# A recurrent layer, attention and four experts on one core: work moved from VectorE to GpSimd and ScalarE, and the order of some steps changed

## The chip, the core and the metric

The kernel runs on one core of a Trainium2 chip. The core has TensorE (PE, matrix products into PSUM; PEld is its weight load), VectorE (DVE), ScalarE (ACT) and GpSimd (POOL), and SyncE (SP), which here only issues transfers. Each works through its own list of instructions in order and meets the others at semaphores. The metric is the device time of one execution in microseconds, here a median of three runs.

## The reference

```python
xn = layernorm(x)                                   # x: 2 x 2048 x 256
s  = rwkv7(xn, ...)                                 # the recurrent layer, 4 heads of 64
g  = silu(ffn(xn, ...))                             # attention with 16 heads of 16, then 4 experts
out = x + s * g

# rwkv7, for each token t of each head (S is 64 x 64):
#   r, k, v, w, a, g: products of xn mixed with the token before it
S = S * decay[t] + (S @ -kk[t])[:, None] * (kk[t] * a[t]) + v[t][:, None] * k[t]
y[t] = S @ r[t]
y = (y - mean(y)) / sqrt(var(y) + eps) * ln_w + ln_b        # per head
s = ((y + sum(r * k * r_k) * v) * g) @ W_o

# ffn: q and k are normalised per head; causal softmax; then
xf = rms(xn + ao) * n2_w
wts = top 2 of 4 of softmax(xf @ gate_w.T), renormalised
ffn = xn + ao + wts0 * gelu(xf @ e0_up) @ e0_down + wts1 * (silu(xf @ e1_w1) * (xf @ e1_w2)) @ e1_down
              + wts2 * (four layers with gelu) + wts3 * (three layers with gelu)
```

## The kernel before

Three phases follow one another, each with its own instruction lists on the five engines.

The **recurrent phase** walks over the sequence in 16 tiles of 128 tokens of both batches. A tile is two chunks of 64 tokens. In a chunk the recurrence is not run token by token: with the features of the chunk (`ari`: the decayed kk and r; `bT`, `kT`: the undecayed b and k), TensorE makes all products within a chunk (`L446`; 8 pairs of heads and chunks, each 448 columns), VectorE multiplies them by masks into `am` (L888), and then a triangular 64x64 matrix per pair is inverted by doubling: a base (`inv` and its transpose `invT`: the identity plus the blocks of size 2; function `base`, L876 to L881) and five levels. A level is a product with `am` (PE, L458), a masked copy `zz` (DVE, L898), two products with `zz` (PE, L458) and two additions into `inv` and `invT` (DVE, L903 and L904). Then the two chunks follow (PE, L490): a right side `g_sb`, `u_sb = inv g_sb`, the new state (DVE, L922 and L924) and the output `y`.

These steps of tile t are the function `back`. Between them `back` calls `give_way()`, at each of 19 places in a tile (slots 0 to 18): there every engine runs the next piece, up to its next `yield`, of two other functions, `tail` of tile t-1 (group norm of y, gate, projection with W_o) and `front` of tile t+1 (layer norm, the token mixes, all projections, the features). So one turn holds three tiles at different stages, and the number of a `yield` says into which gap of `back` a piece falls, on each engine for itself. The jobs of `front` share four PSUM banks; the table `JOBS` says which engine empties each: A for ScalarE, V for VectorE.

`front` also makes q and k of the attention, scales them (L827) and cuts them on VectorE into three bf16 parts, which SyncE stores: high part (L835), remainder (L837), middle part (L841), low part (L843). GpSimd has nothing to do in this phase.

The **attention phase** in the middle is not touched by the change.

The **expert phase** walks over 16 tiles of 128 tokens of both batches. Each fp32 operand is held as a high and a low part, and a product takes three passes (L1736). `normalise(t)` makes xf of the next tile, `cut_xf(t)` its high part (L1915) and low part (L1917) on VectorE, and TensorE's first stage of the next tile waits for the low part. `shift_logits` is a chain of seven small VectorE instructions on the router's logits.

## Time and profile before

| | |
|---|---|
| median of three runs | 2550.2 us (2545.11 to 2552.43) |
| the profiled execution | 2549.82 us, of which its span 2548.1 us |
| busy: PE, PEld | 2361.6 us (93%), 1697.3 us (67%) |
| busy: DVE, ACT, POOL | 1925.7 us (76%), 1282.8 us (50%), 222.1 us (9%) |
| granted clock of TensorE, mean | 0.976 of full speed |

The span is from the first to the last instruction. The phases can be told apart in the page's row of 40 slices by GpSimd, which is idle up to the attention phase (its first instruction after the start is at 1014.70 us), and by the weight loads, which fill the span again from about 1885 us, in the expert phase. A busy share is an average over a phase; what bounds a stage is read from the waits within it. Matmuls are pipelined, so a busy TensorE is not one at its peak.

### The profile page before, as it was taken

To read this page: it belongs to the slowest core of one execution; us is meant where nothing else is said; L and a number is where in the kernel's file an instruction comes from. 1 tells how busy PE (TensorE), PEld (TensorE's weight loads), DVE (VectorE), ACT (ScalarE), POOL (GpSimd) and SP (SyncE) were. 2 spreads that over 40 slices of the span, in tenths; PEclk is the share of its full clock that TensorE was granted. 3 is DMA by queue.
4 is the path that set the end of the run, shared out by engine and by line. 5 is a ranking of instruction groups with operands and counts; after the bars stand their busy time and mean duration, and the time that the engine had idled before them with its cause. 6 is when DMAs were issued, how large, how long until landed. Compare 5 with 4: busy or idle time off the path is not lost. (4 is left out here: it accounts for less than half of the span.)

```text
span 2548.1 us, 68575 instructions
## 1 busy us (share of the span) xinstructions
PE 2361.6 (93%) x27552; PEld 1697.3 (67%) x27552; DVE 1925.7 (76%) x3888; ACT 1282.8 (50%) x1940; POOL 222.1 (9%) x376
## 2 busy tenths in 40 slices
PE   5999999999999995899999999999999999999998
PEld 4777777777777775233333334333359999999998
DVE  6778777878878783698888888889846665756665
ACT  3333343343333331256666676676665555555554
POOL 0000000000000000221011111110351000000000
PEclk9999999999999998599999999999999999999999
DMA  2000010000001100122011111120121101010100
GB/s 81 15 23 23 23 31 23 23 23 23 23 23 27 26 23 19 47 69 67 26 47 49 35 54 37 36 63 6 61 82 34 35 27 38 24 40 22 41 21 29
DMA packets 144242, 90.24 MB, mean 35 GB/s; under 512 B 74688, under 2 KB 136768, under 8 KB 143872
## 3 DMA queue, kind: packets, MB, share of 16 engines
q1 hardware_dynamic: 141008, 79.92, 11.1%
q0 software_dynamic: 1840, 6.03, 0.7%
q8 instruction: 186, 3.05, 0.5%
q10 hardware_dynamic: 1152, 0.79, 0.1%
q14 instruction: 56, 0.46, 0.1%
HBM read 57.02 MB, written 29.36 MB: 34 GB/s over the span
## 5 line engine op out<-in xcount | busy, mean ns | idle before, releaser
L1407 DVE TENSOR_REDUCE a_mx<-ps 128x1 f32<-128x512 f32 (+3 forms) x1152 | 689.1, 655 | 110.6 <-PE ps L1240 56.4
L1383 ACT ACTIVATE a_pt<-ps 128x1024 f32<-128x1024 f32 (+3 forms) x640 | 539.9, 896 | 313.7 <-PE ps L1258 313.3
L1279 PE MATMUL ps<-a_pt,a_v_st 128*32 128x512 f32 (+3 forms) x2560 | 304.8, 548 | 1.1 <-POOL a_pt L1193 1.0
L2018 DVE TENSOR_TENSOR e_h_lo<-v_all,e_h_hi 128x512 fp32r<-128x512 f32 x208 | 146.9, 707 | 182.9 <-ACT e_h_hi L1865 180.0
L1258 PE MATMUL ps<-arena 64*128 64x512 bf16 (+7 forms) x1280 | 198.8, 355 | 18.3 <-ACT a_pt L1383 9.7
L1235 PE MATMUL ps<-arena 64*128 64x512 bf16 (+3 forms) x640 | 199.1, 369 | 16.7 <-DMA arena<-q_scratch 11.0
L1258 PE MATMUL ps<-a_qa,a_ka 64*128 64x512 bf16 (+7 forms) x1280 | 186.6, 349 | 15.9 <-ACT a_pt L1383 10.1
L1863 ACT ACTIVATE v_all<-ps 128x512 f32<-128x512 f32 x176 | 105.3, 598 | 176.8 <-PE ps L1736 174.8
L1235 PE MATMUL ps<-a_ka,a_qa 64*128 64x512 bf16 (+3 forms) x640 | 186.2, 350 | 2.4 <-DVE a_mx L1407 1.1
L1235 PEld LDWEIGHTS ps<-arena 64*128 64x128 bf16 x640 | 58.6, 96 | 161.0 <-DVE a_mx L1407 129.3
L1193 POOL TENSOR_SCALAR_AFFINE_SELECT a_pt<-a_pt 128x256 f32<-128x256 f32 x256 | 103.2, 409 | 695.3 <-ACT a_pt L1383 693.0
L1235 PEld LDWEIGHTS ps<-a_ka,a_qa 64*128 64x128 bf16 x640 | 57.5, 94 | 144.0 <-DVE a_mx L1407 124.3
L1240 PE MATMUL ps<-a_masks 64*128 64x128 bf16 x1024 | 121.5, 221 | 0.0
L458 PE MATMUL r_ps<-r_inv,r_am 64*64 64x64 f32 x2560 | 92.5, 222 | 28.7 <-DVE r_inv L880 24.2
L458 PEld LDWEIGHTS r_ps<-r_inv,r_am 64*64 64x64 f32 x2560 | 82.5, 135 | 52.6 <-issue 52.6
L1865 ACT ACTIVATE e_h_hi<-v_all 128x512 fp32r<-128x512 f32 x176 | 111.2, 632 | 5.6
L1258 PEld LDWEIGHTS ps<-a_qa,a_ka 64*128 64x128 bf16 (+1 forms) x1280 | 64.8, 94 | 70.2 <-ACT a_pt L1383 32.9
L1258 PEld LDWEIGHTS ps<-arena 34*128 34x128 bf16 (+1 forms) x1280 | 69.7, 95 | 62.8 <-ACT a_pt L1383 20.7
L1240 PEld LDWEIGHTS ps<-a_masks 64*128 64x128 bf16 x1024 | 87.7, 97 | 28.3 <-issue 3.2
L1279 PEld LDWEIGHTS ps<-a_pt,a_v_st 128*32 128x32 f32 x2560 | 50.8, 108 | 78.0 <-issue 63.7
L1168 POOL MEMSET arena<- 2x1024 bf16 (+1 forms) x4 | 7.2, 1808 | 1014.3 <-POOLq L127 1014.2
L458 PEld LDWEIGHTS r_ps<-r_zz,r_invT 64*64 64x64 f32 x2048 | 72.8, 147 | 33.4 <-issue 33.4
(333 smaller groups left out, 5494.5 us busy)
## 6 DMA issues: line engine op xcount, KB each, us to landing
v_all<-o_scratch SPq DMA_DIRECT2D x256, 32.0 KB
o_scratch<-a_o_sb SPq DMA_DIRECT2D x31, 256.0 KB, 2.5
q_scratch<-r_q_part SPq DMA_DIRECT2D x192, 32.0 KB, 1.5
k_scratch<-r_k_part SPq DMA_DIRECT2D x192, 32.0 KB, 1.5
a_ka<-k_scratch SPq DMA_DIRECT2D x192, 32.0 KB, 1.8
a_qa<-q_scratch SPq DMA_DIRECT2D x192, 32.0 KB, 1.8
arena<-k_scratch SPq DMA_DIRECT2D x180, 32.0 KB, 1.8
arena<-q_scratch SPq DMA_DIRECT2D x180, 32.0 KB, 1.8
```

The lines of the kernel that those rows point to most:

```text
L458: last = mm(ps[q, bk, 64 * p:64 * p + 64], left[q, p, :], right[q, p, :], start=True, stop=True)
L1168: nc.gpsimd.memset(ka[b][at_row:at_row + 2, 1, :, tok], 1.0).then_inc(s_kones, 1)
L1193: nc.gpsimd.affine_select(strip, strip, [[0, 2], [1, 128]], ALU.is_ge, 0.0, base=0, channel_multiplier=-1).then_inc(s_cut[x], 1)
L1235: last = mm(out[:, width * i:width * i + width], qa[b][rows, 0, qc, h0 // 2 + i, 128 * (qt % 4):128 * (qt % 4) + 128], ka[b][rows, 0, h0 / ...
L1240: last = mm(out[:, width * i + width - 128:width * i + width], cb16[rows, 0, half, :], cb16[rows, 1, half, :], start=False, stop=half == 1 ...
L1258: last = mm(sc[x][:, y, off:512], ka[b][rows, part, x, 128 * j:128 * j + 128], qa[b][rows, part, qc, x, off:512], start=part == 0, stop=pa ...
L1279: last = mm(po[32 * h:32 * h + 32, off:512], v_st[b][:, j, h, :], pt[h // 2][g % 2][:, h % 2, off:512], start=(j == 0), stop=(j == 4 * qc ...
L1383: nc.scalar.activation(pt[x][g % 2][:, :, off:512], sc[x][:, :, off:512], ACT.Exp).then_inc(s_p[x], 1)
L1407: ve.tensor_reduce(mx[:, place_of(h0):place_of(h0) + heads, qt, kc], pm[:, k % RING, 0:heads * width].rearrange("p (h w) -> p h w", h=head ...
L1863: f(tmp[m % 2][:, :, :], two, ACT.Gelu).then_inc(by["A"].sem, by["A"].up())
L1865: f(hi[dst][:, o:o + 2, :], tmp[m % 2][:, :, :], ACT.Copy).then_inc(s_hi.sem, s_hi.up())
L2018: ve.tensor_tensor(lo[dst][:, o:o + 2, :], tmp[m % 2][:, :, :], hi[dst][:, o:o + 2, :], ALU.subtract).then_inc(s_lo.sem, s_lo.up())
```

## The change

Recurrent phase. The transposed base `invT` is made by GpSimd, in four quarters of two pairs each, two instructions a quarter. The other base `inv` takes its mask from the table (`amask`'s last part is now the mask `low0`), so that one addition is left of it on VectorE. The cut of q and k into three parts moves to GpSimd. The copies of `vst` and `g2` out of PSUM move to ScalarE. The row statistics of the next tile move out of `front`'s start to a place ahead of `bonus`. On TensorE, `ks` moves from slot 12 to slot 14, `vst` from slot 16 to slot 17, and the group norm's sum (`group_squares`) from the middle of the products to behind them; the wait for the last level moves from the head of the first chunk to its product into bank 6. The g1 projection waits for each half of its mix by itself, and the mix for w follows `zz` of the first level.

Expert phase. ScalarE makes the high part of xf (`keep_high`), and VectorE makes the low part ahead of `shift_logits`.

```diff
-                ("qs", "A"), ("ks", "A"), ("vst", "V"), ("g2", "V"), ("b", "V")]
+                ("qs", "A"), ("ks", "A"), ("vst", "A"), ("g2", "A"), ("b", "V")]
...
-                pe.wait_ge(s_mix.sem, s_mix.at(t, 1))
-                project("g1", two(w_in["g1"]), two(mixed["g"]))
+                free("g1")
+                for h in range(HALVES):
+                    pe.wait_ge(s_mix.sem, s_mix.at(t, h + 1))
+                    last = mm(bank("g1", wide=COLS), w_in["g1"][:, h, :], mixed["g"][:, h, :], start=(h == 0), stop=(h == HALVES - 1))
+                last.then_inc(s_job.sem, s_job.up())
...
                 yield 11
+                yield 12
+                yield 13
                 pe.wait_ge(s_hsq.sem, s_hsq.at(t, 2))
                 per_half("ks", const("ones16"), hsq["k"])
-                for k in range(12, 16):
-                    yield k
+                yield 14
+                yield 15
+                yield 16
                 free("vst")
...
                     if p == 3:
                         give_way()
                 give_way()
+                if t:
+                    group_squares(t - 1)
...
                     if lev == 0:
-                        pe.wait_ge(s_base.sem, s_base.at(t, 2))
+                        pe.wait_ge(s_base.sem, s_base.at(t, 4))
...
-                pe.wait_ge(s_vst.sem, s_vst.at(t, 0))
-                pe.wait_ge(s_invsb.sem, s_invsb.at(t, LEVELS - 1))
+                pe.wait_ge(took["A"].sem, took["A"].at(t, taken["vst"][1], back=1))
...
                     into(7, vv, prod(4), False)
+                    if c == 0:
+                        pe.wait_ge(s_invsb.sem, s_invsb.at(t, LEVELS - 1))
                     into(6, prod(5), vv, True)
...
+        @block.gpsimd
+        def _(pool):
...
+            def transposed_base(t):
+                n = PAIRS // 4
+                for i in range(4):
+                    p = slice(n * i, n * i + n)
+                    pool.wait_ge(s_amsb.sem, s_amsb.at(t, n * i + n))
+                    if i == 3:
+                        pool.wait_ge(s_first.sem, s_first.at(t, 2))
+                    gp.tensor_tensor(invT[:, p, :], am[:, p, 0, :], const("low0t").unsqueeze(1).to_broadcast([128, n, 64]),
+                                     ALU.mult).then_inc(base_step.sem, 1)
+                    pool.wait_ge(base_step.sem, base_step.at(t, i + 1))
+                    gp.tensor_tensor(invT[:, p, :], invT[:, p, :], const("eye64").unsqueeze(1).to_broadcast([128, n, 64]),
+                                     ALU.add).then_inc(s_base.sem, 1)
+            def cut_parts(t):
+                for i, n in enumerate("qk"):
+                    hi, mid, lo = (part[n][:, k, :, :] for k in range(3))
+                    pool.wait_ge(s_scaled.sem, s_scaled.at(t, i + 1))
+                    if t is not FIRST:
+                        pool.wait_ge(s_parts.sem, s_parts.at(t, 1, back=1))
+                    gp.tensor_copy(hi, raw[n][:, :, :]).then_inc(cut_step.sem, 1)
...
+            cut_parts(FIRST)
+            for t in range(NT):
+                transposed_base(t)
+                if t < NT - 1:
+                    cut_parts(t)
...
                 last.then_inc(s_feat.sem, 1)
+                ready("vst")
+                f(v_st[:, :, :, :].rearrange("p a g d -> p (a g d)"), bank("vst"), ACT.Copy
+                  ).then_inc(took["A"].sem, took["A"].up())
+                ready("g2")
+                f(gT[:, :, :], halves(bank("g2")), ACT.Copy).then_inc(took["A"].sem, took["A"].up())
...
                 mix("g")
+                yield 2
                 mix("w")
-                yield 2
...
+                if t < NT - 2:
+                    statistics(t + 1)
                 ready("b")
...
-                    ve.tensor_tensor(inv[:, p, :], am[:, p, 6, :], wide("low0", n=n), ALU.mult)
-                    ve.tensor_tensor(invT[:, p, :], am[:, p, 0, :], wide("low0t", n=n), ALU.mult
-                                     ).then_inc(back_step.sem, back_step.up())
-                    dve.wait_ge(back_step.sem, back_step.at(t))
-                    ve.tensor_tensor(inv[:, p, :], inv[:, p, :], wide("eye64", n=n), ALU.add).then_inc(s_first.sem, s_first.up())
-                    ve.tensor_tensor(invT[:, p, :], invT[:, p, :], wide("eye64", n=n), ALU.add
-                                     ).then_inc(s_base.sem, s_base.up())
+                    ve.tensor_tensor(inv[:, p, :], am[:, p, 6, :], wide("eye64", n=n), ALU.add).then_inc(s_first.sem, s_first.up())
...
-                dve.wait_ge(s_base.sem, s_base.at(t))
+                dve.wait_ge(s_first.sem, s_first.at(t))
                 give_way()
+                dve.wait_ge(s_base.sem, s_base.at(t, 4))
...
+            def keep_high(t):
+                act.wait_ge(s_hid.sem, s_hid.at(t, len(BLOCKS)))
+                act.wait_ge(s_xf.sem, s_xf.at(t, 1))
+                act.sem_inc(s_passed, 1)
+                f(hi["xf"][:, :, :], xf[:, :, :], ACT.Copy).then_inc(s_xfhi.sem, 1)
...
                     roots(t)
+                    keep_high(t)
                     exps(t)
...
-                ve.tensor_copy(hi["xf"][:, :, :], xf[:, :, :]).then_inc(dve_step.sem, dve_step.up())
-                dve.wait_ge(dve_step.sem, dve_step.at(t))
+                dve.wait_ge(s_xfhi.sem, s_xfhi.at(t, 0))
...
                         if more and name == "e1_w2":
+                            cut_xf(t)
                             shift_logits(t)
-                            cut_xf(t)
```

VectorE in a turn of the recurrent phase, from the second half of the masked products `r_am` to the first `r_zz`; `r_dx`, `r_xg` and `r_xw` are the token difference and the mixes for g and w. Before:

```order
L888 TENSOR_TENSOR r_am<-r_ps,cst 128x448 x4
L876 TENSOR_TENSOR r_inv<-r_am,cst 128x256
L877 TENSOR_TENSOR r_invT<-r_am,cst 128x256
L880 TENSOR_TENSOR r_inv<-r_inv,cst 128x256
L881 TENSOR_TENSOR r_invT<-r_invT,cst 128x256
L750 TENSOR_TENSOR r_dx<-xn_all 128x512
L728 SCALAR_TENSOR_TENSOR r_xg<-r_dx,vec,xn_all 128x256 x2
L728 SCALAR_TENSOR_TENSOR r_xw<-r_dx,vec,xn_all 128x256 x2
L898 TENSOR_TENSOR r_zz<-r_ps,cst 128x512
```

The same place of the changed kernel:

```order
L938 TENSOR_TENSOR r_am<-r_ps,cst 128x448 x4
L932 TENSOR_TENSOR r_inv<-r_am,cst 128x256
L826 TENSOR_TENSOR r_dx<-xn_all 128x512
L811 SCALAR_TENSOR_TENSOR r_xg<-r_dx,vec,xn_all 128x256 x2
L949 TENSOR_TENSOR r_zz<-r_ps,cst 128x512
```

Of the four instructions of the base one is left, and the mix for w stands behind `r_zz`.

TensorE in a turn, from the last level to the update of the first chunk (`r_k_sq` is the job `ks`, `r_g_sb` and `r_u_sb` the right side and the solution of the chunk). Before:

```order
L458 MATMUL r_ps<-r_invT,r_zz 64x64 x16
L324 MATMUL r_ps<-r_k_sq,cst 128x256 x2
L490 MATMUL r_ps<-r_v_st,r_am 64x64 x8
L490 MATMUL r_ps<-r_state,r_ari 64x64 x8
L490 MATMUL r_ps<-r_ari,r_state 64x64 x8
L490 MATMUL r_ps<-r_am,r_v_st 64x64 x8
L490 MATMUL r_ps<-r_v_st,r_am 64x64 x8
L490 MATMUL r_ps<-r_g_sb,r_invT 64x64 x8
L490 MATMUL r_ps<-r_u_sb,r_am 64x64 x8
```

The same place of the changed kernel:

```order
L472 MATMUL r_ps<-r_invT,r_zz 64x64 x16
L503 MATMUL r_ps<-r_v_st,r_am 64x64 x8
L503 MATMUL r_ps<-r_state,r_ari 64x64 x8
L503 MATMUL r_ps<-r_ari,r_state 64x64 x8
L503 MATMUL r_ps<-r_am,r_v_st 64x64 x8
L503 MATMUL r_ps<-r_v_st,r_am 64x64 x8
L503 MATMUL r_ps<-r_g_sb,r_invT 64x64 x8
L324 MATMUL r_ps<-r_k_sq,cst 128x256 x2
L503 MATMUL r_ps<-r_u_sb,r_am 64x64 x8
```

`ks` stands now between the product that makes `u` and the one that needs its copy `r_u_sb`; in the second chunk `vst` moves to that place in the same way.

VectorE in a turn from the scaling of q to the state of the second chunk. Before:

```order
L827 SCALAR_TENSOR_TENSOR r_q_raw<-r_q_raw,vec,r_q_sq 128x256 x2
L835 CAST r_q_part<-r_q_raw 128x512
L837 TENSOR_TENSOR r_q_raw<-r_q_raw,r_q_part 128x512
L841 CAST r_q_part<-r_q_raw 128x512
L843 TENSOR_TENSOR r_q_part<-r_q_raw,r_q_part 128x512
L922 TENSOR_TENSOR r_stmp<-r_state,r_ps 128x256
L924 TENSOR_TENSOR r_state<-r_stmp,r_p_end 128x256
```

GpSimd of the changed kernel, from the last quarter of a base to the cut of q:

```order
L577 TENSOR_TENSOR r_invT<-r_am,cst 128x128
L580 TENSOR_TENSOR r_invT<-r_invT,cst 128x128
L590 CAST r_q_part<-r_q_raw 128x512
L592 TENSOR_TENSOR r_q_raw<-r_q_raw,r_q_part 128x512
L594 CAST r_q_part<-r_q_raw 128x512
L596 TENSOR_TENSOR r_q_part<-r_q_raw,r_q_part 128x512
```

The four instructions of a cut leave VectorE between the scaling and the state; on GpSimd, which had no row in this phase, a turn has eight of the base and eight of the cuts.

## Rows read from the trace of the kernel before

**Rows 1.** Stretches: length, busy of PE, PEld, DVE, ACT, POOL; clock, DMA share, GB/s

```profile
541.60:601.70 60.10, 56.25 (x940) 47.26 (x940) 47.77 (x101) 22.19 (x45) 0.00 (x0) 0.97 0.10 24
543.00:546.00 3.00, 2.52 (x20) 1.76 (x22) 3.00 (x9) 0.38 (x1) 0.00 (x0) 0.64 0.00 0
2085.00:2126.00 41.00, 40.21 (x316) 39.62 (x315) 26.26 (x62) 22.61 (x34) 2.57 (x2) 1.00 0.11 32
```

**Rows 2.** Timeline, products to first level: start, length, engine, instruction, idle before, releaser

```profile
531.36 0.54 PE L446 MATMUL r_ps<-r_ari,r_bT 64*64 64x192 f32 x4
...
533.25 2.38 DVE L888 TENSOR_TENSOR r_am<-r_ps,cst 128x448 f32<-128x448 f32 x4
...
540.22 0.42 DVE L876 TENSOR_TENSOR r_inv<-r_am,cst 128x256 f32<-128x256 f32 x1
...
541.59 1.15 PE L458 MATMUL r_ps<-r_inv,r_am 64*64 64x64 f32 x32 [1.47 <-DVE r_inv L880]
...
543.48 1.75 PE L317 MATMUL r_ps<-r_xg,r_g 128*128 128x256 f32 x4 [0.74 <-DVE r_xg L728]
544.13 0.68 DVE L898 TENSOR_TENSOR r_zz<-r_ps,cst 128x512 f32<-128x512 f32 x1
...
545.16 1.97 PE L458 MATMUL r_ps<-r_zz,r_invT 64*64 64x64 f32 x32
...
553.28 1.15 PE L458 MATMUL r_ps<-r_zz,r_invT 64*64 64x64 f32 x32
```

**Rows 3.** Timeline of the two chunks of a turn, TensorE and VectorE

```profile
517.93 1.13 PE L324 MATMUL r_ps<-r_k_sq,cst 128*128 128x256 f32 x4
522.57 0.68 PE L490 MATMUL r_ps<-r_u_sb,r_am 64*64 64x64 f32 x16 [0.56 <-ACT r_u_sb L672]
523.29 0.42 DVE L922 TENSOR_TENSOR r_stmp<-r_state,r_ps 128x256 f32<-128x256 f32 x1 [1.26 <-PE r_ps L490]
523.75 0.42 DVE L924 TENSOR_TENSOR r_state<-r_stmp,r_p_end 128x256 f32<-128x256 f32 x1
526.21 1.13 PE L412 MATMUL r_ps<-r_centre,r_vT 64*64 64x64 f32 x32
528.35 0.68 PE L490 MATMUL r_ps<-r_u_sb,r_am 64*64 64x64 f32 x16 [0.55 <-ACT r_u_sb L672]
```

**Rows 4.** Timeline, the cut of q on VectorE, first and last of four

```profile
519.69 0.43 DVE L835 CAST r_q_part<-r_q_raw 128x512 bf16<-128x512 f32 x1
...
521.34 0.69 DVE L843 TENSOR_TENSOR r_q_part<-r_q_raw,r_q_part 128x512 bf16<-128x512 f32 x1
```

**Rows 5.** Groups by line on GpSimd: busy, mean ns, idle before, releaser

```profile
L1689 POOL TENSOR_TENSOR e_fin<-e_fin,v_all 128x512 f32<-128x512 f32 x15 | 19.1, 1276 | 567.3 <-ACT e_fin L1838 567.3
...
L1533 POOL CAST arena<-a_stage 128x512 fp32r<-128x512 f32 x7 | 4.3, 617 | 7.8 <-DMA a_stage<-in_e_l 3.6 <-DMA a_stage<-in_e_down 2.8 <-DMA a_stage<-in_e_w 1.4
```

**Rows 6.** Timeline, one VectorE instruction beside a GpSimd one, and alone

```profile
1901.93 1.29 POOL L1536 TENSOR_TENSOR e_e_w_lo<-v_all,e_e_w_hi 128x512 fp32r<-128x512 f32 x1
1902.11 1.13 DVE L1970 TENSOR_TENSOR e_wt<-e_wt,e_den 128x8 f32<-128x8 f32 x1
...
2271.60 0.17 DVE L1970 TENSOR_TENSOR e_wt<-e_wt,e_den 128x8 f32<-128x8 f32 x1
```

**Rows 7.** Timeline, the end of an expert turn

```profile
2295.11 0.16 DVE L1924 COPY lg<-ps 128x8 f32<-128x8 f32 x1
2296.64 0.21 ACT L1832 ACTIVATE ex<-lg 128x8 f32<-128x8 f32 x1 [6.34 <-DVE lg L1937]
2297.10 0.69 DVE L1917 TENSOR_TENSOR arena<-v_all,arena 128x512 fp32r<-128x512 f32 x1
2297.92 0.30 PEld L1736 LDWEIGHTS ps<-arena,e_l_hi 128*128 128x128 f32 x2 [1.02 <-issue]
```

**Rows 8.** Timeline, TensorE in the first and in the last turn

```profile
52.27 0.90 PE L446 MATMUL r_ps<-r_ari,r_bT 64*64 64x192 f32 x4 [5.10 <-DVE r_am L888]
...
961.14 1.15 PE L458 MATMUL r_ps<-r_inv,r_am 64*64 64x64 f32 x32 [2.07 <-DVE r_inv L880]
```

More of the change, by code:

```diff
@@ L426, in apart, with group_squares @@
                 pe.sem_inc(s_passed, 1)
+            def group_squares(t):
+                pe.wait_ge(s_ysq.sem, s_ysq.at(t, 1))
+                for h in range(2):
+                    last = mm(ps[:, 7, COLS * h:COLS * h + COLS], ones64, ysq[:, h, :], start=True, stop=True)
+                last.then_inc(s_gvar.sem, s_gvar.up())
             def back(t, give_way):
@@ L529, in tail @@
                 yield 0
-                pe.wait_ge(s_ysq.sem, s_ysq.at(t, 1))
-                for h in range(2):
-                    last = mm(ps[:, 7, COLS * h:COLS * h + COLS], ones64, ysq[:, h, :], start=True, stop=True)
-                last.then_inc(s_gvar.sem, s_gvar.up())
+                if t == NT - 1:
+                    group_squares(t)
                 for k in range(1, 6):
@@ L625, in front @@
                     f(hsq[n][:, :, :], halves(bank("a" + n)), ACT.Square).then_inc(s_hsq.sem, 1)
+                    if t is not FIRST:
+                        act.wait_ge(s_cut.sem, s_cut.at(t, i + 1, back=1))
                     f(raw[n][:, :, :], halves(bank("a" + n)), ACT.Copy).then_inc(took["A"].sem, took["A"].up())
@@ L644, in front @@
                 f(hsq["k"][:, :, :], hsq["k"][:, :, :], ACT.Exp, scale=-0.5).then_inc(s_rqk.sem, 1)
-                for k in range(12, 18):
+                for k in range(14, 18):
                     yield k
@@ L719, in cut, with statistics @@
                 return ap.rearrange("p (c t) -> p c t", c=CB)
+            def statistics(t):
+                dve.wait_ge(s_x.sem, s_x.at(t, 1))
+                for b in range(B):
+                    last = ve.bn_stats(bn6[:, b, :], x_tok[:, b, :])
+                last.then_inc(s_bn.sem, 1)
+                dve.wait_ge(s_bn.sem, s_bn.at(t, 1))
+                dve.sem_inc(s_passed, 1)
+                for b in range(B):
+                    last = ve.bn_aggr(mv[:, b, :], bn6[:, b, :])
+                last.then_inc(s_var.sem, 1)
             def front(t):
@@ L729, in mix @@
                                                        xn_all[:, h, :, bass.ds((t + 1) * TT + 1, TT)], ALU.mult, ALU.add)
[L730 to L741 removed]
+                        last.then_inc(s_mix.sem, s_mix.up())
+                if t is FIRST:
+                    statistics(t)
                 yield 0
@@ L823, in front @@
                 for i, n in enumerate("qk"):
-                    hi, mid, lo = (part[n][:, k, :, :] for k in range(3))
                     dve.wait_ge(s_rqk.sem, s_rqk.at(t, i + 1))
@@ L850, in front @@
                     ve.tensor_copy(p_end[:, c, :, :], ends[:, c, :, :, CH - 1])
-                ready("vst")
-                ve.tensor_copy(v_st[:, :, :, :].rearrange("p a g d -> p (a g d)"), bank("vst")
-                               ).then_inc(took["V"].sem, took["V"].up())
-                dve.sem_inc(s_vst.sem, 1)
-                ready("g2")
-                ve.tensor_copy(gT[:, :, :], halves(bank("g2"))).then_inc(took["V"].sem, took["V"].up())
+                if t < NT - 2:
+                    statistics(t + 1)
                 ready("b")
@@ L2123, in host_tables @@
     one = np.ones((64, 64))
-    put("amask", two(np.concatenate([i < j, i <= j, one, i < j, i <= j, one, i > j], axis=1)))
     put("eye64", two(i == j))
     off = lambda n: (i // (2 * n) == j // (2 * n)) & ((i // n) % 2 == 1) & ((j // n) % 2 == 0)
-    put("low0", two(off(1)))
+    put("amask", two(np.concatenate([i < j, i <= j, one, i < j, i <= j, one, off(1)], axis=1)))
     put("low0t", two(off(1).T))
```

78 lines of the change are left out of this document (36 added, 42 removed).

## The prediction, made before the changed kernel was run

> **What bounds the kernel now.** I read the stretches first, one turn of the recurrent phase and one of the expert phase. A turn of the recurrent phase takes 60.1 us, of which TensorE is busy 56.25 and VectorE 47.77 [rows 1]. So TensorE bounds it, and 60.10 - 56.25 = 3.85 us a turn is all that its waits are worth. Beside the waits there is the clock: in the stretch from 543 to 546 the granted clock is 0.64 of the full 2.4 GHz, that is, the 1.2 GHz level for most of it, right after TensorE had idled ahead of the first level, and the same product with zz that takes 1.15 us in a later level takes 1.97 us there [rows 1, 2]. An expert turn is busy 40.21 of 41.00 us on TensorE, GpSimd hardly [rows 1].
>
> Then the timeline shows where TensorE waits. In the recurrent turn it waits 1.47 us for the base `inv` ahead of the first level, 0.74 us for the mix of g1 [rows 2], and 0.56 and 0.55 us for the copy `u_sb` in the two chunks [rows 3]: 3.32 of the 3.85 us. In the expert turn it waits once, 1.02 us at the end, for the low part of xf [rows 7]. The reader should see that VectorE's cut of q [rows 4] is not among the causes: in the chunk, VectorE itself sits idle 1.26 us ahead of `stmp`, for TensorE [rows 3]. So its 4.5 us a turn (two cuts) hide already, and taking them from VectorE is worth nothing there.
>
> **The recurrent turn, part by part.** What VectorE loses: six of the eight instructions of the base, the two cuts and two copies. Only the base is on the path. Its second half starts at 540.22 with four instructions of 0.42 us that follow each other at about 0.35, behind four masked products that start with the whole row at 533.25 [rows 2]. With one instruction left a half, 2 x 3 x 0.35 = 2.1 us go ahead of the first level; the products themselves start earlier too, since statistics and copies no longer stand between bonus and them. TensorE has the pairs, the transposes and now the group norm's sum in this stretch, from 531.36 on [rows 2], about 8 us of its own work, and what it works is then late next. I take the 1.47 us as gone (bounds 0.7 and 1.47, if one half of the base stays in the way, or none).
>
> The g1 wait of 0.74 us: the first half now starts with half a mix. VectorE still does the difference `dx` and both halves behind the base; the gain is 0.74 if it keeps ahead, and I charge what hinders it below.
>
> The chunks: `ks` and `vst` are 1.13 us each of TensorE's time [rows 3] and stand now in the two waits for `u_sb`, of 0.56 and 0.55 us. Each overfills its gap by a little, so the gain is the gap: 1.11 us a turn (bounds 0 and 1.11). ScalarE gets two copies of some 0.6 us behind the features; they delay the squares of y, but the sum over these is moved behind all eight pairs, which covers 1.2 us. If that cover were gone, 1.2 us would come back in each turn.
>
> The clock: if the idle stretch ahead of the first level is gone, g1 falls from 1.75 us to the 1.13 us of `ks`, a job of the same four products, and the zz product from 1.97 to 1.15 [rows 2, 3]: 0.62 + 0.82 = 1.44 us. The bounds are 0 and 1.44; I take the whole, since the dip comes behind the longest idle stretch of the turn and that one shrinks most.
>
> Gross: 1.47 + 0.74 + 1.11 + 1.44 = 4.76 us a turn.
>
> What the change adds: sixteen GpSimd instructions a turn. A subtraction of this size takes it 1.276 us and a cast 0.617 us [rows 5]; the 0.43 and 0.69 us of VectorE [rows 4] become a cut of 2 x 1.28 + 2 x 0.62 = 3.8 us, 4.1 us with the hand-overs. An instruction of the base has a quarter of the columns: no less than 1.276/4 = 0.32 and no more than the cast of four times the columns, 0.62; I take 0.47 us. A turn then has 7.6 us of cuts and 3.8 us of base, 11.4 us, in 56: GpSimd itself doesn't bound.
>
> But the two engines get in each other's way. A VectorE instruction that takes 0.17 us alone took 1.13 us when it started 0.18 us behind a GpSimd subtraction of 1.29 us: it ended with it, 1903.24 against 1903.22 [rows 6]. In the new order, two places are exposed on the path. One is `state` of the first chunk, which reads `stmp` and `p_end`: the cut of q starts where VectorE's did, at 519.7 [rows 4], and ends at 523.8; `state`, at 523.75 before [rows 3], would come some 0.6 us sooner and meets the last subtraction, 0.65 us (bounds 0 and 1.28, one subtraction). The second is the last quarter of the base, which GpSimd starts only when `inv` is done: its two instructions fall on `dx` and the mix for g, and zz waits for them as well. I take 0.65 us of their 0.94 (bounds 0 and 1.24). Behind `state` stand the scaling of k, and through the chunk's state TensorE's next product; behind the base stand zz, the mixes and all of the first level. Transfers move little: the parts of k are stored about 1 us later, and the next turn's cut needs them gone only some 50 us on.
>
> The Trainium skill, page "SBUF — State Buffer", section "Who interferes with whom", states this as a lock: a VectorE instruction with two SBUF inputs, or in a two-port mode, and a GpSimd instruction that reads SBUF exclude each other, and the later one blocks to the end of the other. Rows 6 agree. By that rule the masked products and `stmp`, with one input from PSUM, go free, while `state`, `dx`, the mixes and `inv` do not; without any lock the sum would be 1.3 us a turn better, 2465 us.
>
> Net: 4.76 - 0.65 - 0.65 = 3.46, say 3.4 us a turn. Bounds: 4.76 with no lock, and 4.76 - 0.77 - 1.11 - 1.44 - 1.28 - 1.24, which is below nothing, if each term falls out badly.
>
> Fourteen full turns make 47.6 us. In the first turn TensorE waits 5.10 us for the masked products, behind the first tile's cuts and copies on VectorE [rows 8]. These leave, but GpSimd must finish the two cuts before its first quarter of a base: I take 3 us of it (0 to 6). In the last turn, without a front, the wait is 2.07 us [rows 8]; three short instructions leave: 1 us (0 to 2).
>
> **The expert turn.** The logits' chain starts on VectorE at 2295.11, and the low part, its cast ahead of it, follows at 2297.10; TensorE starts at 2297.92 after 1.02 us [rows 7]. Now the low part starts at about 2295.1, 2 us sooner, which is more than the wait. ScalarE does the high part within its own 6.34 us of idling [rows 7], and its exponentials come 0.7 us later at most, on an engine whose first block follows TensorE's by over a microsecond. What is late next is TensorE itself. There are 15 such ends: 15 x 1.02 = 15.3 us (bounds 11 and 15.3, if the low part becomes ready up to 0.3 us late).
>
> **Sum.** 47.6 + 3 + 1 + 15.3 = 66.9 us off the profiled execution's 2549.8 us (span 2548.1 and 1.7 around it; the median of the runs is 2550.2): 2483 us.
>
> **The rivals.**
> 1. The dip of the clock stays, since some idle time is left at the same place (half of the g1 wait, the wait for the last quarter). For it: g1 still waits for a VectorE that the lock hinders. Against it: no other stretch of the turn shows the dip. 14 x 1.44 = 20 us come back: 2503 us.
> 2. GpSimd's base takes the place of the wait removed, the recurrent phase gains nothing, and only the expert turns pay: 2549.8 - 15.3 = 2534.5 us. For it: the last quarter starts only when `inv` is done. Against it: two short instructions against 4.8 us.
> 3. Slower: GpSimd's instructions hold VectorE's two-input ones for their whole length. All 11.4 us a turn on the path would make 14 x (11.4 - 4.76) = 93 us, less 19.3 for the rest: 2624 us. It decides from (4.76 x 14 + 19.3)/14 = 6.1 us a turn on the path, over half of GpSimd's time. Rows 6 speak for the size of a single hit; against it speaks that seven of eight instructions of the cuts run where VectorE idles or works from PSUM.
> 4. The high part does not do what it says: ScalarE waits for the last hidden block and comes no sooner than VectorE did. Then the 15.3 us stay: 2498 us. The 6.34 us of idling speak against it.
>
> **How the numbers follow.** Forecast 62%, with its own range 2465 to 2498 us; rival 1, 19%; rival 2, 9%; rival 3, 5%; rival 4, 5%. A measurement of this kernel can tell about 0.3%, 7.7 us, from no change. Of rival 2, with part of the lock added, I give 4% to no change; that makes faster 0.91, same 0.04, slower 0.05. For 8 in 10 the range takes in rivals 1 and 4, and of rival 2 the better half: 2462 to 2528 us.
>
> **What would show it.** Right: a recurrent turn of 56 to 57 us; no wait of TensorE over 0.5 us ahead of the first level, at the full clock; no wait for `u_sb`; expert turns of 40.0 us without the last wait. `state` of the first chunk longer than 0.42 us, ending with a GpSimd subtraction, would show the first lock, `dx` or the g mix the second. Wrong: TensorE waiting for `invT` or zz over 1.5 us, the dip of the clock still there, `u_sb` still waited for, or VectorE's instructions longer than before outside these two places.

## The result and the profile after

The changed kernel takes 2458.8 us (median of 4 runs, 2453.0 to 2461.6) against 2550.9 us before: ratio 0.964, 95% interval 0.962 to 0.966. The profiled execution took 2457.9 us, 91.9 us less than the one before. The forecast was 2483 us with a range from 2462 us: the direction held, the gain was 25 us larger than forecast, and the time lies 3 us below the range.

Where the 91.9 us went is read from four stretches of the profile: the first turn of the recurrent phase, its fourteen full turns, its last turn (to the first instruction of the attention phase), and the expert phase from its first turn to its last (fifteen distances of one of ScalarE's instructions). The columns are those of [rows 1]. Before:

```profile
44.11:108.20 64.09, 54.40 (x926) 46.78 (x927) 51.13 (x112) 20.54 (x43) 0.00 (x0) 0.95 0.11 26
108.20:951.50 843.30, 783.38 (x13164) 658.25 (x13162) 678.87 (x1430) 320.77 (x633) 0.00 (x0) 0.98 0.10 24
951.50:1014.70 63.20, 40.82 (x825) 35.51 (x824) 25.16 (x46) 7.01 (x14) 0.00 (x1) 0.92 0.06 16
1943.30:2541.90 598.60, 586.41 (x4581) 577.81 (x4579) 379.54 (x894) 325.50 (x489) 38.62 (x30) 1.00 0.10 31
```

After:

```profile
43.56:98.95 55.39, 50.68 (x926) 43.93 (x927) 42.21 (x88) 21.48 (x44) 17.39 (x23) 1.00 0.11 26
98.95:877.80 778.85, 752.73 (x13164) 639.05 (x13162) 584.34 (x1203) 330.67 (x661) 157.93 (x224) 1.00 0.10 26
877.80:936.75 58.95, 39.56 (x826) 34.41 (x824) 22.80 (x39) 8.22 (x17) 3.88 (x8) 0.91 0.08 20
1865.70:2450.00 584.30, 583.07 (x4581) 577.65 (x4580) 372.49 (x880) 334.09 (x503) 38.59 (x30) 1.00 0.11 32
```

The first turn gives 8.7 us, the full turns 64.45 (4.60 each), the last one 4.25, the expert turns 14.3; the rest is 0.2. In the full turns TensorE idles 59.9 us before and 26.1 after, and its busy time falls by 30.65 us although it issues the same 13164 products: the granted clock is 1.00 instead of 0.98, and the profile draws the last product ahead of a wait longer than its distance to the next one (0.63 against 0.47 us ahead of `u_sb`), so such a tail counts as busy and goes with the wait.

The groups of TensorE in the full turns show which waits went (count, busy us, mean ns, idle before). Before:

```profile
L458 PE MATMUL r_ps<-r_inv,r_am 64*64 64x64 f32 x2240 | 81.1, 222 | 20.7 <-DVE r_inv L880 20.7
L317 PE MATMUL r_ps<-r_xg,r_g 128*128 128x256 f32 x56 | 22.8, 548 | 9.6 <-DVE r_xg L728 9.6
L490 PE MATMUL r_ps<-r_u_sb,r_am 64*64 64x64 f32 x448 | 19.5, 226 | 16.4 <-ACT r_u_sb L672 16.4
```

After:

```profile
L458 PE MATMUL r_ps<-r_ari,r_bT 64*64 64x192 f32 x448 | 56.7, 329 | 7.1 <-DVE r_am L938 7.1
L503 PE MATMUL r_ps<-r_u_sb,r_am 64*64 64x64 f32 x448 | 19.0, 221 | 1.0 <-issue 1.0
L503 PE MATMUL r_ps<-r_state,r_ari 64*64 64x64 f32 x448 | 18.4, 220 | 7.0 <-DVE r_state L975 7.0
L342 PE MATMUL r_ps<-r_xg,r_g 128*128 128x256 f32 x56 | 15.4, 398 | 6.7 <-DVE r_xg L811 6.7
```

The waits for `inv` and `u_sb` are gone; 0.5 us a turn each stand in three other places: the last pairs, the state of the first chunk, g1. One turn's timeline has them all. From the pairs to the product with xw, answering [rows 2]:

```profile
544.92 0.54 PE L458 MATMUL r_ps<-r_ari,r_bT 64*64 64x192 f32 x4
551.00 0.54 PE L458 MATMUL r_ps<-r_ari,r_bT 64*64 64x192 f32 x4 [0.51 <-DVE r_am L938]
552.41 1.03 PE L437 MATMUL r_ps<-r_yg,cst 128*128 128x256 f32 x4
553.37 1.15 PE L472 MATMUL r_ps<-r_inv,r_am 64*64 64x64 f32 x32
554.99 1.10 PE L342 MATMUL r_ps<-r_xg,r_g 128*128 128x256 f32 x4 [0.48 <-DVE r_xg L811]
556.02 1.15 PE L472 MATMUL r_ps<-r_zz,r_invT 64*64 64x64 f32 x32
558.04 0.43 PE L351 MATMUL r_ps<-r_xw,r_w 128*64 128x256 f32 x1
```

The first level starts without a wait, behind the group norm's sum, and g1 and the product with zz take 1.10 and 1.15 us, not 1.75 and 1.97: no dip of the clock. The chunks ahead of it, answering [rows 3]:

```profile
530.67 1.15 PE L472 MATMUL r_ps<-r_invT,r_zz 64*64 64x64 f32 x32
534.55 1.13 PE L324 MATMUL r_ps<-r_k_sq,cst 128*128 128x256 f32 x4
535.61 0.68 PE L503 MATMUL r_ps<-r_u_sb,r_am 64*64 64x64 f32 x16
537.73 0.68 PE L503 MATMUL r_ps<-r_state,r_ari 64*64 64x64 f32 x16 [0.50 <-DVE r_state L975]
540.08 1.13 PE L418 MATMUL r_ps<-r_centre,r_vT 64*64 64x64 f32 x32
541.91 0.68 PE L503 MATMUL r_ps<-r_u_sb,r_am 64*64 64x64 f32 x16 [0.71 <-issue]
```

`ks` and `vst` stand in the gaps. The 0.71 us of issue (TensorE idle with no wait that the profile shows) is no part of the pattern: some turns have such a stall there, in both kernels (below). And these are the meetings of VectorE and GpSimd in the same turn:

```profile
536.14 1.16 POOL L596 TENSOR_TENSOR r_q_part<-r_q_raw,r_q_part 128x512 bf16<-128x512 f32 x1
536.34 0.42 DVE L973 TENSOR_TENSOR r_stmp<-r_state,r_ps 128x256 f32<-128x256 f32 x1 [2.87 <-PE r_ps L503]
536.80 0.78 DVE L975 TENSOR_TENSOR r_state<-r_stmp,r_p_end 128x256 f32<-128x256 f32 x1
549.25 1.08 DVE L821 TENSOR_SCALAR r_xn_tok<-r_x_tok,r_mv,r_rstd 128x256 f32<-128x256 f32 x2
549.72 0.45 POOL L580 TENSOR_TENSOR r_invT<-r_invT,cst 128x128 f32<-128x128 f32 x1
553.30 0.95 DVE L826 TENSOR_TENSOR r_dx<-xn_all 128x512 f32<-128x512 f32 x1 [0.20 <-ACT xn_all L627]
```

`stmp`, with one input from PSUM, takes its 0.42 us inside GpSimd's subtraction; `state` takes 0.78 instead of 0.42, `xn_tok` 1.08 instead of 0.73, `dx` 0.95 instead of 0.69.

**Turns taken apart.** For each turn I took four starts from TensorE's timeline: the first pair, the first level's product, the product with xw, the last level's product (invT, zz). The table has the value of a full turn without dip or stall, in us (some have the mean over all fourteen beside it). A dip is a full turn in which the granted clock of the second stretch is 0.60 to 0.74; in all other full turns it is 1.00 there. Stalls are what the fourteen turns have above the table's value in the last stretch, summed. The first turn has the same stretches.

| kernel | pairs to first level | first level to xw | xw to last level | last level to next pairs | dips | stalls | first turn, first two |
|---|---|---|---|---|---|---|---|
| before | 10.23 | 5.38 (mean 6.04) | 28.86 | 14.50 | 9 | 7.7 | 15.99, 6.53 |
| after | 8.45 | 4.67 (mean 4.68) | 28.86 | 13.32 | 0 | 4.3 | 10.24, 4.79 |
| e2 cuts on VectorE | 8.45 | 4.68 | 28.85 | 12.97 | 0 | 4.8 | 13.41, 4.79 |
| e3 base on VectorE | 8.90 | 4.85 | 28.85 | 13.32 | 0 | 4.7 | 10.69, 4.96 |
| e4 before, jobs only | 10.24 | 5.38 (mean 5.82) | 28.85 | 12.96 | 6 | 5.3 | 14.51, 5.38 |
| e5 xn_tok first | 8.11 | 4.67 | 28.85 | 13.32 | 0 | 4.0 | 10.26, 4.78 |
| e6 state first | 8.45 | 4.67 | 28.85 | 12.97 | 0 | 4.0 | 10.25, 4.79 |
| e7 cuts mixed | 8.11 | 4.67 | 28.86 | 12.96 | 0 | 4.9 | 10.25, 4.78 |
| e8 sum among pairs | 8.83 | 4.79 | 28.86 | 13.32 | 0 | 4.0 | 10.23, 5.73 |
| e9 inv repeated | 10.17 | 4.53 (mean 4.96) | 28.86 | 13.32 | 4 | 4.7 | 12.08, 5.94 |
| e10 both waits | 8.11 | 4.67 | 28.85 | 12.97 | 0 | 4.0 | 10.25, 5.72 |
| e11 cut doubled | 8.46 | 4.67 | 28.86 | 12.96 | 0 | 4.4 | 10.55, 9.80 |
| e12 statistics behind | 8.78 | 4.67 | 28.85 | 13.32 | 0 | 3.5 | 10.25, 4.78 |

So a full turn gains 1.78 + 0.71 + 1.18 = 3.67 us in its pattern, 0.66 in dips and 0.24 in stalls. One turn can look like a dip by its length: the ninth of the sixteen has 5.05 to 5.33 us in the second stretch of e2, e3, e5, e6, e7 and e10. The clock is at 1.00 there; TensorE stalls at the issue of the product with zz, as in e10:

```profile
495.17 0.74 PE L472 MATMUL r_ps<-r_zz,r_invT 64*64 64x64 f32 x19 [0.44 <-issue]
```

### The profile page after: what moved, and what is told of

Read it like the earlier page. It is cut to its first block and busy times, and to the rows that moved or that the text cites. A ratio compares the mean times of both kernels' runs of the same rounds, so it can differ in the third digit from the quotient of the medians.

```text
span 2456.2 us, 68642 instructions
## 1 busy us (share of the span) xinstructions
PE 2324.6 (95%) x27552; PEld 1675.2 (68%) x27552; DVE 1810.2 (74%) x3617; ACT 1304.1 (53%) x1987; POOL 401.7 (16%) x632
## 5 line engine op out<-in xcount | busy, mean ns | idle before, releaser
L1740 POOL TENSOR_TENSOR e_fin<-e_fin,v_all 128x512 f32<-128x512 f32 x15 | 19.1, 1277 | 551.8 <-ACT e_fin L1896 551.8
L590 POOL CAST r_q_part<-r_q_raw 128x512 bf16<-128x512 f32 x16 | 9.8, 609 | 568.3 <-DVE r_q_raw L902 568.3
L472 PE MATMUL r_ps<-r_inv,r_am 64*64 64x64 f32 x2560 | 91.9, 221 | 5.4 <-DVE r_invT L955 4.5
```

The lines of the kernel that those rows point to most:

```text
L472: last = mm(ps[q, bk, 64 * p:64 * p + 64], left[q, p, :], right[q, p, :], start=True, stop=True)
```

## The experiments

Each is the kernel named, with the edit shown in its main lines; A, B and C are the theories of the expectation ahead of each result. The runs of before beside them have medians of 2553.5 us (e1 to e4), 2549.2 (e5 to e8) and 2554.0 (e9 to e12).

**e1, the expert part alone, on the kernel before.**

```diff
+                    keep_high(t)
...
-                ve.tensor_copy(hi["xf"][:, :, :], xf[:, :, :]).then_inc(dve_step.sem, dve_step.up())
-                dve.wait_ge(dve_step.sem, dve_step.at(t))
+                dve.wait_ge(s_xfhi.sem, s_xfhi.at(t, 0))
```

> The kernel before with the expert part of the change alone (ScalarE makes the high part of xf, VectorE makes the low part ahead of the logits' chain). Theory A, the account by turns of the trace of the changed kernel (14.3 us of its 91.9 us lie in 15 expert turns): 2551 - 14 = 2537 us, with expert turns of 40.2 us instead of 41.2. Theory B, the forecast's term, 15 x 1.02: 2535.6 us. Theory C, the expert part pays only together with the rest: 2551 us.

Measured 2537.0 us, ratio 0.994 (0.991 to 0.996). A and B lie too near each other to be told apart; C is refuted, and the part stands by itself: the expert turns take 40.2 us as in the changed kernel, against 41.3 before. In the changed kernel ScalarE makes the high part 5 us ahead and TensorE's weights come without a wait, where [rows 7] had 1.02 us:

```profile
2206.03 0.63 ACT L1890 ACTIVATE arena<-v_all 128x512 fp32r<-128x512 f32 x1 [1.56 <-PE ps L1787]
2209.29 0.69 DVE L1975 TENSOR_TENSOR arena<-v_all,arena 128x512 fp32r<-128x512 f32 x1
2211.06 0.30 PEld L1787 LDWEIGHTS ps<-arena,e_l_hi 128*128 128x128 f32 x2
```

**e2, the cuts back on VectorE, in the changed kernel.**

```diff
-            cut_parts(FIRST)
-                if t < NT - 1:
-                    cut_parts(t)
+                    ve.tensor_copy(hi, raw[n][:, :, :]).then_inc(cut_step.sem, 1)
+                    ve.tensor_tensor(raw[n][:, :, :], raw[n][:, :, :], hi, ALU.subtract).then_inc(cut_step.sem, 1)
...
```

> The changed kernel with the cuts of q and k given back to VectorE at the places that they had before; the transposed base stays on GpSimd. Theory A (as the forecast said, the cuts hide on VectorE in the chunks; on GpSimd they cost the state of the first chunk 0.36 us a turn): the chunks get 0.36 us shorter in 14 turns, -5 us, and the first turn gets some 4 us longer since the first tile's cuts stand ahead of its masked products again: 2458 us, between 2454 and 2462. Theory B (taking the 4.5 us a turn from VectorE is what paid beyond the forecast): stmp or the scaling come late and a turn gets 1 to 4 us longer, 2473 to 2520 us.

Measured 2459.4 us, as A said. The chunks are 0.35 us shorter in each full turn, and the first turn is 4.6 us longer: 3.2 us up to its first level, the rest stalls of issue in its chunks that other runs show too. The two cancel. Moving the cuts pays in the first turn alone.

**e3, the transposed base back on VectorE.**

```diff
-                transposed_base(t)
+                    ve.tensor_tensor(invT[:, p, :], am[:, p, 0, :], wide("low0t", n=n), ALU.mult
+                                     ).then_inc(base_step.sem, base_step.up())
+                    dve.wait_ge(base_step.sem, base_step.at(t))
+                    ve.tensor_tensor(invT[:, p, :], invT[:, p, :], wide("eye64", n=n), ALU.add
+                                     ).then_inc(s_base.sem, s_base.up())
```

> The changed kernel with the transposed base given back to VectorE, two instructions for each half; the cuts stay on GpSimd. Theory A (the base stands on the path between the pairs and the first level): two instructions a half are 2 x 2 x 0.35 = 1.4 us more from the pairs to the first level, less 0.35 us for xn_tok that GpSimd no longer holds; some 0.3 us come back at dx and the mix for g: 0.75 us in each of 16 turns, 2471 us; with the dip of the clock back, whose mean was 0.66 us a turn, 2481 us. Theory B (what paid there was the order of statistics and copies, not the base): 2454 to 2460 us.

Measured 2469.0 us: A without the dip. The base on GpSimd is worth 0.45 us a turn ahead of the first level, a quarter of what that stretch gained, and 0.18 us behind it. That is net of the lock: with the base on VectorE, `xn_tok` takes 0.73 us again and `dx` 0.69.

**e4, the moved jobs and copies alone, on the kernel before.**

```diff
-                ("qs", "A"), ("ks", "A"), ("vst", "V"), ("g2", "V"), ("b", "V")]
+                ("qs", "A"), ("ks", "A"), ("vst", "A"), ("g2", "A"), ("b", "V")]
...
-                for k in range(12, 16):
-                    yield k
+                yield 14
+                yield 15
+                yield 16
```

> The kernel before with the moved jobs alone: ks and vst in the two gaps ahead of u_sb, the wait for the last level behind the first products of the chunk, and the copies of vst and g2 on ScalarE. Theory A (a gap is the distance of the starts less the usual distance, 1.19 - 0.47 = 0.72 us, and it is won twice a turn): the stretch from the last level to the next pairs goes from 14.50 to 13.0 us, 1.5 x 15 = 22 us; the two copies of 0.6 us that leave VectorE ahead of its masked products give up to 1.2 us more up to the first level, 1.1 x 15 = 16 us: 2513 us, and 2503 us if the dip of the clock goes with the shorter wait. Theory B (the forecast's terms, the idle time that the profile shows): 1.11 x 15 = 16.6 us from the gaps and nothing from the copies: 2534 us.

Measured 2516.6 us, ratio 0.986 (0.984 to 0.989), between the two. The gaps are worth 1.54 us a turn, as A said; the copies that leave VectorE are worth nothing in a full turn (10.24 us as before), since `bonus` then waits for TensorE's job b and everything behind it comes no sooner. That half of A was wrong:

```profile
513.11 0.24 DVE L860 COPY r_p_end<-r_xw 128x4 f32<-128x4 f32 x2
514.58 0.69 DVE L862 TENSOR_TENSOR r_bonus<-r_ps,r_vT 128x512 f32<-128x512 f32 x1 [1.24 <-PE r_ps L324]
```

**e5, xn_tok ahead of GpSimd's second quarter, and e6, state ahead of the last subtraction,** both in the changed kernel.

```diff
+                    if i == 1 and t < NT - 1:
+                        pool.wait_ge(s_xn.sem, s_xn.at(t, 1))
```

> The changed kernel where GpSimd starts its second quarter of the base only when VectorE has made xn_tok. Theory A (GpSimd's addition holds the second xn_tok instruction, 1.08 us for the two instead of 0.73, and that delay ends as TensorE's wait of 0.51 us ahead of the last pair): the pairs to the first level take 8.10 us instead of 8.45, the wait ahead of the last pair goes from 0.51 to 0.16 us, 0.35 us in 15 turns: 2459 - 5 = 2454 us. Theory B (the wait comes from the masked products' own pace): 8.45 us as now, 2459 us.

```diff
+                    if t is not FIRST:
+                        pool.wait_ge(s_state.sem, s_state.at(t, i + 1))
```

> The changed kernel where GpSimd starts the last subtraction of each cut only when VectorE has made the state of the first (for q) and of the second chunk (for k). Theory A (a subtraction of 1.16 us holds the state of the first chunk, 0.78 us instead of 0.42, and TensorE waits 0.50 us for it): state takes 0.42 us, the stretch from the last level to the next pairs goes from 13.32 to 12.97 us, 0.36 x 15 = 5 us: 2454 us. Theory B (the later subtraction holds what follows, the scaling of k, the statistics or the first masked products, which stand on the path too): 2459 us or up to 10 us more.

Measured 2456.1 and 2453.7 us. Both differences lie near what the times can tell, but the turns settle it: 8.45 becomes 8.11 us in e5, 13.32 becomes 12.97 in e6, as A said in both. The rows of e5, then of e6:

```profile
547.38 0.73 DVE L823 TENSOR_SCALAR r_xn_tok<-r_x_tok,r_mv,r_rstd 128x256 f32<-128x256 f32 x2
548.79 0.54 PE L458 MATMUL r_ps<-r_ari,r_bT 64*64 64x192 f32 x4 [0.16 <-DVE r_am L940]
```

```profile
534.54 0.42 DVE L977 TENSOR_TENSOR r_state<-r_stmp,r_p_end 128x256 f32<-128x256 f32 x1
535.11 1.39 POOL L598 TENSOR_TENSOR r_q_part<-r_q_raw,r_q_part 128x512 bf16<-128x512 f32 x1 [1.31 <-DVE r_state L977]
```

In e6 it is GpSimd that is held, 1.39 us instead of 1.16, and nobody waits for it.

**e7, all cuts but the first tile's on VectorE, with e5's wait.**

```diff
+                    if t is FIRST:
+                        for k in range(3):
+                            yield 12 + 3 * i + k
+                        continue
+                    ve.tensor_copy(hi, raw[n][:, :, :]).then_inc(cut_step.sem, 1)
...
```

> The changed kernel with the cuts of all tiles but the first on VectorE again, the first tile's on GpSimd as now, and xn_tok ahead of GpSimd's second quarter. Theory A (the move of the cuts pays in the first turn alone, 4.6 us, and costs 0.35 us in each full turn; xn_tok is worth 0.35 us a turn): a full turn takes 55.30 - 0.70 = 54.6 us, the first one 55.5, and 2459 - 10 = 2449 us. Theory B (VectorE, busier by 4.5 us a turn, gives it back elsewhere): 2455 us or more.

Measured 2454.9 us. The full turns have the 54.6 us of A, the whole is 4 us faster, not 10. In its profiled run the levels of the last turn take 28.8 us against 25.9 in the changed kernel's, and the attention phase, which no edit touches, is 2.6 us longer; the instructions of both are the same.

**e8, the group norm's sum back among the pairs.**

```diff
                     if p == 3:
                         give_way()
+                        if t:
+                            group_squares(t - 1)
                 give_way()
-                if t:
-                    group_squares(t - 1)
```

> The changed kernel with the sum over the squares of y back among the pairs, where it was before; so TensorE idles ahead of the first level again, some 0.8 us by the trace (inv ends at 553.10, the transposes at 552.4). Theory A (the stretch is VectorE's chain, the sum only fills what TensorE would idle): the pairs to the first level take 8.3 us instead of 8.45, and the clock stays at its full level: 2456 to 2459 us. Theory B (idle time ahead of the first level brings the clock's dip back, 1.12 us in a turn that has it): the first level to the product with xw takes 5.8 us in half of the turns and more, 2465 to 2475 us. Theory C (the sum waits there for the squares, which ScalarE now makes behind two copies): the pairs take 0.5 us longer or more, 2465 us.

Measured 2465.6 us. C's time came out, but none of the three mechanisms: TensorE starts the sum without a wait for the squares. The stretch is 0.38 us longer, as TensorE comes late to the later pairs (the second four masked products take 2.89 us instead of 2.40), and the dip does not come in any full turn, though TensorE idles again:

```profile
554.98 2.89 DVE L938 TENSOR_TENSOR r_am<-r_ps,cst 128x448 f32<-128x448 f32 x4
558.48 1.15 PE L472 MATMUL r_ps<-r_inv,r_am 64*64 64x64 f32 x32 [0.69 <-DVE r_inv L932]
```

**e9, the second half of inv made five times.**

```diff
+                for _ in range(4):
+                    ve.tensor_tensor(inv[:, PAIRS // 2:, :], am[:, PAIRS // 2:, 6, :], wide("eye64", n=PAIRS // 2), ALU.add
+                                     ).then_inc(back_step.sem, back_step.up())
+                    dve.wait_ge(back_step.sem, back_step.at(t))
```

> The changed kernel where VectorE makes the second half of inv four times more (the same values, one behind the other), so that TensorE idles ahead of the first level as long as it did before the change: inv then ends 4 x 0.45 = 1.8 us later, which is 1.5 us of TensorE's time. Theory A (the idle stretch ahead of the first level brings the clock's dip, as in the kernel before, where 9 of 14 full turns had 1.1 us of it): 1.5 to 1.8 us a turn and 1.1 us in half of the turns, 2459 + 16 x 1.6 + 8 x 1.1 = 2493 us; the first level to the product with xw takes 6.5 us in many turns, 5.4 in the others. Theory B (the dip comes from elsewhere, as e8 with 0.7 us of idle time there and no dip lets one think): 5.4 us or less in all turns, 2485 us.

Measured 2494.2 us. With 1.65 us of idle time in every turn the dip is back in four of fourteen, 1.4 us each. A turn with it, then one without, and the two stretches with the clock (column before the last two):

```profile
284.00 1.15 PE L472 MATMUL r_ps<-r_inv,r_am 64*64 64x64 f32 x32 [1.65 <-DVE r_inv L932]
285.32 1.73 PE L342 MATMUL r_ps<-r_xg,r_g 128*128 128x256 f32 x4 [0.17 <-DVE r_xg L811]
286.98 1.97 PE L472 MATMUL r_ps<-r_zz,r_invT 64*64 64x64 f32 x32
...
343.90 1.20 PE L342 MATMUL r_ps<-r_xg,r_g 128*128 128x256 f32 x4 [0.17 <-DVE r_xg L811]
345.10 1.15 PE L472 MATMUL r_ps<-r_zz,r_invT 64*64 64x64 f32 x32
```

```profile
282.00:292.00 10.00, 8.17 (x115) 6.17 (x114) 8.43 (x19) 3.99 (x7) 1.41 (x2) 0.83 0.01 3
341.00:351.00 10.00, 8.25 (x148) 6.49 (x148) 9.73 (x22) 3.71 (x6) 1.41 (x2) 1.00 0.02 4
```

Over all kernels, TensorE idles 1.47 to 1.66 us ahead of the first level in the full turns of before, e1, e4 and e9, and 24 of these 56 turns have the dip (e1 has five). In the other ten kernels it idles 0.69 us there or not at all, and none of 140 turns has it. So in the full turns the longer idle time is what lets the dip happen, and it does not happen in each turn that has it. In the first turn 0.68 us ahead of the first level went with a dip in e8 and e10, and not in the changed kernel. What picks the turns stays open.

**e10, both waits of e5 and e6 together.**

```diff
+                        pool.wait_ge(s_xn.sem, s_xn.at(t, 1))
...
+                        pool.wait_ge(s_state.sem, s_state.at(t, i + 1))
```

> The changed kernel with both waits on GpSimd: the second quarter of the base behind xn_tok, and the last subtraction of each cut behind the state of its chunk. Theory A (the two collisions are independent): 8.10 us from the pairs to the first level and 12.97 us from the last level to the next pairs, a full turn of 54.6 us, 2459 - 10 = 2449 us. Theory B (as in e7, where the turns got that short and the whole only 4 us faster, since the clock's dips of the last turn and of the attention phase vary by some us from run to run): turns of 54.6 us and 2449 to 2456 us.

Measured 2450.3 us, ratio 0.959 (0.957 to 0.960), against 0.964 (0.962 to 0.966) for the changed kernel, each beside its own runs of before: the fastest, and the intervals don't meet. The medians differ by 8.5 us, the turns by 14 x 0.70 = 9.8. A full turn takes 54.6 us; the two collisions add up.

**e11, both casts and the last subtraction of each cut made twice.**

```diff
+                    for _ in range(2):
+                        step(gp.tensor_copy(hi, raw[n][:, :, :]))
...
+                    step(gp.tensor_tensor(lo, raw[n][:, :, :], mid, ALU.subtract))
                     gp.tensor_tensor(lo, raw[n][:, :, :], mid, ALU.subtract).then_inc(s_cut.sem, 1)
```

> The changed kernel where GpSimd makes both casts and the last subtraction of each cut twice (the same values): 2 x (2 x 0.61 + 1.16 + 0.3) = 5.4 us more of GpSimd's time in each tile. Theory A (GpSimd's time costs only where one of its instructions meets a VectorE instruction on the path): state of either chunk is held by up to one subtraction, 0.4 to 1.2 us a turn more, and the first turn gets some 5 us longer as the first tile's cuts stand ahead of its base: 2459 + 6 to 18 + 5 = 2470 to 2482 us. Theory B (GpSimd's instructions hold VectorE for their whole length, the forecast's slower rival): 15 x 5.4 = 81 us, 2540 us.

Measured 2457.8 us, the same as the changed kernel, so below A and far below B. The first turn is 5.4 us longer, as A said. In the full turns A is half right. The first chunk's `state`, for which TensorE waits, is free again in thirteen of fourteen (0.42 us, the last stretch 12.96): GpSimd's repeated cast stands beside it and is held instead, 1.57 us for the two against 1.28 elsewhere. The second chunk's `state` is held in thirteen of them, for up to 1.22 us, and the next stretch, from the pairs to the first level, stays at 8.46 us:

```profile
318.29 1.57 POOL L600 CAST r_q_part<-r_q_raw 128x512 bf16<-128x512 f32 x2
318.96 0.42 DVE L981 TENSOR_TENSOR r_state<-r_stmp,r_p_end 128x256 f32<-128x256 f32 x1
323.76 1.15 POOL L598 TENSOR_TENSOR r_k_raw<-r_k_raw,r_k_part 128x512 f32<-128x512 f32 x1
323.97 1.22 DVE L981 TENSOR_TENSOR r_state<-r_stmp,r_p_end 128x256 f32<-128x256 f32 x1
```

What a collision costs goes by its place on the path and by who comes first, not by GpSimd's total time; more of that time can move it to where nobody waits.

**e12, the statistics behind bonus.**

```diff
                 ready("b")
...
+                if t < NT - 2:
+                    statistics(t + 1)
                 yield 18
```

> The changed kernel with the statistics of the next tile's rows behind bonus again. Theory A (VectorE's chain from the job b to the first level sets this stretch: bonus waits for b, and the statistics, 0.75 + 0.15 + 0.25 us, then stand ahead of the masked products, which start 1.91 us behind the pairs in e4 and 1.10 us in the changed kernel): 0.8 us in each of 14 turns, 8.45 becomes 9.25 us, 2470 us. Theory B (that place has slack, since TensorE is busy with the pairs): 8.45 to 8.6 us, 2459 us.

Measured 2461.0 us: 0.33 us a turn, between A and B. In this stretch TensorE and VectorE take turns as the one that is late: in the changed kernel's turn shown above the masked products wait 0.30 us for the pairs, and the last pair 0.51 us for them. Base 0.45, sum 0.38 and statistics 0.33 us are each measured with the others in place; they make 1.16 of the 1.78 us. The rest was not tried alone; the mask that is in the table now, which takes an instruction from each half, is a candidate.

## Why the prediction was right and wrong

The time missed the range. Most of its mechanisms showed; the step that failed is the sizing of the gains in the sum, for a full turn (3.4 us taken, 4.6 measured) and for the two end turns (4 us taken, 13 measured). One of its signs of being wrong came too: a VectorE instruction longer outside the two places named, `xn_tok`.

- **The first turn, the largest miss: 3 us taken, 8.7 measured.** The step "in the first turn TensorE waits 5.10 us ... I take 3 us of it" gave this turn its own wait only and none of the terms of a full turn, which it has too: 15.99 to 10.24 from the pairs to the first level, 6.53 to 4.79 to xw, and 1.18 in the chunks. Of the 5.75 us the cuts are 3.17 (e2), the moved jobs and copies alone 1.48 (e4).
- **The chunks: 1.11 - 0.65 taken, 1.18 measured.** Two terms were mis-sized. The gap was read as the idle time shown, 0.56 and 0.55 us. By starts it is larger: u_sb in 5.71 us after the last level's product became 4.94, and the way from the second chunk's first use of `state` to its u_sb went from 4.03 to 3.28 without the lock (e2): 0.77 + 0.75, since the product ahead of a wait is drawn at 0.63 us while the next one usually starts 0.47 us after it. e4 measures the same 1.54 us alone. The lock on `state` is 0.35 us, not 0.65 (e6).
- **Pairs to first level: 1.47 taken, 1.78 measured.** The wait went, as said. What was not foreseen: the small waits between pairs went too, a new one of 0.51 us came ahead of the last pair, and 0.35 us of it is `xn_tok` held by GpSimd's quarter (e5). The prediction placed the lock at `dx` and the mix for g and not here. That "copies no longer stand between" was worth nothing (e4).
- **The clock: 1.44 taken, 0.66 measured.** The mechanism held (no dip in a full turn after, back with idle time in e9), but the term came from one turn and was multiplied by fourteen, where nine have it, most at 1.1 us. Rival 1 did not happen.
- **g1 and zz: 0.74 - 0.65 taken, 0.71 measured.** `dx` and the mix are held 0.26 and 0.08 us, and the 0.48 us wait for g1 stays; but in turns without a dip the zz product had a wait of its own of 0.35 us, which the turn shown in [rows 2] hides. This error and the clock's nearly cancel, which is luck.
- **The last turn: 1 us taken, 4.3 measured.** 2.0 us are the pairs. Another 2.1 lie in its levels, which take 25.3 to 30.5 us over all fourteen traces, and the length goes with the clock: 25.9 us at 1.00 in the changed kernel, 28.0 at 0.88 before, but also 29.0 at 0.88 in e2. One pair of traces can't credit these 2.1 us to the change.
- **Stalls, not in the sum: 3.4 us.** One turn of the profiled run before lost 3.3 us around the second u_sb: a stall of 1.50 us at the issue of a product, and behind it the clock at 0.68 from 286 to 291 us. What causes the stalls was not found; e1, with the recurrent phase of before, has 8.7 us of them, and the other kernels of the table 3.5 to 5.3.
- **The expert turns: 15.3 taken, 14.3 measured.** Right: TensorE idles 12.2 us in the stretch before and 1.2 after, and the wait is gone.
- **The cuts are worth nothing in the chunks:** right (e2), and the rival with GpSimd's whole length on the path is refuted (e11). The Trainium skill, page "SBUF — State Buffer", section "Who interferes with whom", describes an exclusive lock, in which the one that issues first holds the other to its end, and counts tensor_scalar among the operations that can take the shared ports. The trace agrees: `xn_tok` took 1.08 us for 0.73 with GpSimd's quarter beside it, and `stmp`, with an input from PSUM, went free. The forecast left that instruction out of its list.

In the sum: 14 x (4.6 - 3.4) = 17 us from the full turns, 5.7 and 3.3 from the end turns, less 1.0 at the experts: 25 us. The low end was wrong for the same reason: 4.76 us a turn without any lock was taken as the most, with gaps read as idle time, a first turn of at most 6 us and a last one of at most 2. Even with every term at its best, 14 x 4.76 + 6 + 2 + 15.3 = 89.9 us, the sum gives 2460 us.

## What to carry to other kernels

A gap that a job can fill is read from the distance of starts less the usual distance, and not from the idle time alone; and a term read in one turn is checked over all turns before it is multiplied, the end turns with all the terms that they share. What two engines that lock each other out cost goes by place: a wait for the short instruction on the path, put on the engine that has time (e5, e6), removes it. A small gain is better seen in the starts of each turn, which mostly agree within 0.02 us, than in whole times that spread over some us.

## What was not expected of the hardware

VectorE's tensor_scalar with one SBUF tensor was held by GpSimd (1.08 us for 0.73). Making three of the four instructions of GpSimd's cut twice cost nothing in a full turn (e11: 54.9 us at best, 55.3 in the changed kernel). And equal idle time ahead of the same product, 1.65 us, brought the clock's dip in four turns of fourteen (e9). With 0.69 us it came in none of the fourteen full turns of e8, and yet in its first turn with 0.68.
